# Mixing the values of a cross-attention block: one float32 product in place of three products of rounded halves

### What does this kernel compute?

```python
h = layernorm(x)                                   # (4, 1024, 256)
q = (h @ Wq + bq).reshape(b, sq, 16, 64)
k = (ctx @ Wk + bk).reshape(b, 77, 16, 64)
v = (ctx @ Wv + bv).reshape(b, 77, 16, 64)
scores = einsum('bqhd,bkhd->bhqk', q, k) / 8.0
attn = softmax(scores, axis=-1)
out = einsum('bhqk,bkhd->bqhd', attn, v).reshape(b, sq, 1024)
out = out @ Wo + bo + h
x = x + tanh(g_xattn) * (normalise(out) * ln_gamma + ln_beta)
h = bit_linear(layernorm(x), w1)                   # rows quantised to 8 bits, ternary weights
h = silu(depthwise_conv1d(h, conv_w, conv_b))
x = x + tanh(g_ffn) * bit_linear(h, w2)
```

### What does the change do?

The transposed probabilities are copied from the bank as float32 (`pT_sb`) and the folded values too (`vo_sb`); each of the ten products of a row tile is one float32 product of these. VectorE's subtractions for probabilities and folded values are gone; those for the rows (`xT_lo`) and the folded keys stay, with a counter of their own (`x_lo`). The mixing and the transpositions now wait for ScalarE's copy (`t_hi`), and the fold for whichever engine copied the tile.

```diff
         qk_lo = sb("qk_lo", [P, ND, HK], f32r)
-        vo_hi = sb("vo_hi", [P, NKT, D], f32r)
-        vo_lo = sb("vo_lo", [P, NKT, D], f32r)
+        vo_sb = sb("vo_sb", [P, NKT, D])
         k_blk = sb("k_blk", [P, NJ, PAIR])
         v_blk = sb("v_blk", [P, NV, PAIR + 2 * P])
         kT = sb("kT", [P, B, NJ, NK])
@@ -120,8 +119,7 @@
         wqT = sb("wqT", [P, NJ, 1 + D])
         wo_sb = sb("wo_sb", [P, NJ, D])
         E = sb("E", [P, 2, NKT * P])
-        pT_hi = sb("pT_hi", [P, NKT, P], f32r)
-        pT_lo = sb("pT_lo", [P, NKT, P], f32r)
+        pT_sb = sb("pT_sb", [P, NKT, P])
         y = sb("y", [P, 3, D])
...
                 T_USE[use] = len(T_USE)
         NU = len(T_USE)
+        USE_AT = sorted(T_USE, key=T_USE.get)
...
+        def fold_done(eng, b, n):
+
+            if n >= VO_ACT:
+                wait(eng, vo_act, b, n - VO_ACT, NFOLD - VO_ACT)
+            else:
+                wait(eng, fold_lo, b, n, VO_ACT)
 
...
                     k0, nk = CHUNKS[c]
-                    t_high(("p", t, c), pT_hi[:, k0:k0 + nk, :].rearrange("p k r -> p (k r)"))
+                    t_high(("p", t, c), pT_sb[:, k0:k0 + nk, :].rearrange("p k r -> p (k r)"))
...
                     if n >= VO_ACT:
-                        nc.scalar.activation(vo_hi[:, FOLDS[n][1], :], fold_bank(n)[:, 0:D], ACT.Copy).then_inc(vo_high_act, 1)
+                        nc.scalar.activation(vo_sb[:, FOLDS[n][1], :], fold_bank(n)[:, 0:D], ACT.Copy).then_inc(vo_act, 1)
...
-                def t_low(use, hi, lo):
-                    n = T_USE[use]
+                def x_low(t):
+                    n = T_USE["x", t]
+                    wait(dve, scores_done, b, 3 * (t - 2) + 2, 3 * NT)
                     wait(dve, t_hi, b, n, NU)
-                    nc.vector.tensor_tensor(lo, pT[n % 2][:, 0:lo.shape[1]], hi.bitcast(f32), ALU.subtract)\
-                        .then_inc(t_lo, 1)
-
-                def x_low(t):
-                    wait(dve, scores_done, b, 3 * (t - 2) + 2, 3 * NT)
-                    t_low(("x", t), xT_hi[:, t % 2, :, :].rearrange("p m r -> p (m r)"),
-                          xT_lo[:, t % 2, :, :].rearrange("p m r -> p (m r)"))
-
-                def p_low(t, c):
-                    k0, nk = CHUNKS[c]
-                    wait(dve, mixed_chunk, b, 3 * (t - 1) + c, 3 * NT)
-                    t_low(("p", t, c), pT_hi[:, k0:k0 + nk, :].rearrange("p k r -> p (k r)"),
-                          pT_lo[:, k0:k0 + nk, :].rearrange("p k r -> p (k r)"))
+                    nc.vector.tensor_tensor(xT_lo[:, t % 2, :, :].rearrange("p m r -> p (m r)"), pT[n % 2][:, 0:ND * P],
+                                            xT_hi[:, t % 2, :, :].rearrange("p m r -> p (m r)").bitcast(f32),
+                                            ALU.subtract).then_inc(x_lo, 1)
 
                 def fold_low(n):
                     what, i, m = FOLDS[n]
@@ -932,12 +928,7 @@
 
                         if n < VO_ACT:
                             wait(dve, fold_filled, b, n, NFOLD)
-                            nc.vector.tensor_copy(vo_hi[:, i, :], bank[:, 0:D]).then_inc(vo_high, 1)
-                            wait(dve, vo_high, b, i, VO_ACT - NQ)
-                        else:
-                            wait(dve, vo_high_act, b, n - VO_ACT, NFOLD - VO_ACT)
-                        nc.vector.tensor_tensor(vo_lo[:, i, :], bank[:, 0:D], vo_hi[:, i, :].bitcast(f32),
-                                                ALU.subtract).then_inc(fold_lo, 1)
+                            nc.vector.tensor_copy(vo_sb[:, i, :], bank[:, 0:D]).then_inc(fold_lo, 1)
                         return
                     wait(dve, fold_hi, b, n, NQ)
...
                         right(2 * s - 2)
-                    if attend and s == NT:
-                        p_low(NT - 1, 2)
                     hidden_part(0)
...
-                        if 1 <= s < NT:
-                            p_low(s - 1, 2)
                         if 1 <= s < NT - 1:
                             x_low(s + 1)
...
                         if 1 <= s <= NT:
                             y_rows(s - 1)
-                        if s < NT:
-                            p_low(s, 0)
-                            p_low(s, 1)
                         if s == 0 and not first:
                             x_rows(1)
...
                 def bank_free(use):
                     n = T_USE[use]
-                    wait(pe, t_lo, b, n - 2, NU)
+                    if n >= 2:
+                        before = USE_AT[n - 2]
+                        if before[0] == "x":
+                            wait(pe, x_lo, b, before[1], NT)
+                        else:
+                            wait(pe, t_hi, b, n - 2, NU)
                     return pT[n % 2]
...
                 def scores(t, g):
                     if g == 0:
-                        wait(pe, t_lo, b, T_USE["x", t], NU)
+                        wait(pe, x_lo, b, t, NT)
...
                 def mixed(t, c):
-                    wait(pe, t_lo, b, T_USE["p", t, c], NU)
+                    wait(pe, t_hi, b, T_USE["p", t, c], NU)
                     if c == 0:
                         wait(pe, y_ready, b, t - 1, NT)
                     k0, nk = CHUNKS[c]
                     for k in range(nk):
-                        terms = [(pT_hi, vo_hi), (pT_hi, vo_lo), (pT_lo, vo_hi)]
-                        for i, (p_, v_) in enumerate(terms):
-                            last = nc.tensor.matmul(pO[:, 0:D], p_[:, k0 + k, :], v_[:, k0 + k, :],
-                                                    start=(k0 + k == 0 and i == 0),
-                                                    stop=(k0 + k == NKT - 1 and i == 2))
+                        last = nc.tensor.matmul(pO[:, 0:D], pT_sb[:, k0 + k, :], vo_sb[:, k0 + k, :],
+                                                start=(k0 + k == 0), stop=(k0 + k == NKT - 1))
                     last.then_inc(mixed_chunk, 1)
```

More of the change, by code:

```diff
@@ L233, in flamingo_gated_block @@
         fold_hi = sem("fold_hi")
-        vo_high = sem("vo_high")
-        vo_high_act = sem("vo_high_act")
+        vo_act = sem("vo_ready_act")
         fold_lo = sem("fold_lo")
@@ L243, in flamingo_gated_block @@
         t_hi = sem("t_hi")
-        t_lo = sem("t_lo")
+        x_lo = sem("x_lo")
         scores_done = sem("scores_done")
@@ L1325, in fold_keys @@
                     wait(pe, exp_done, b - 1, 3 * NT - 1, 3 * NT)
-                    wait(pe, t_lo, b - 1, NU - 1, NU)
+                    wait(pe, t_hi, b - 1, NU - 1, NU)
+                    wait(pe, x_lo, b - 1, NT - 1, NT)
                     wait(pe, y_ready, b - 1, NT - 1, NT)
@@ L1332, in fold_keys @@
                         if n >= NB:
-                            wait(pe, fold_lo, b, n - NB, NFOLD)
+                            fold_done(pe, b, n - NB)
                         bank = fold_bank(n)
@@ L1341, in fold_values @@
                 def fold_values():
-                    wait(pe, t_lo, b, T_USE["x", 1], NU)
+                    wait(pe, x_lo, b, 1, NT)
                     for n in range(NQ, NFOLD):
@@ L1347, in fold_values @@
                         i = FOLDS[n][1]
-                        wait(pe, fold_lo, b, n - 3, NFOLD)
+                        fold_done(pe, b, n - 3)
                         bank = fold_bank(n)
@@ L1360, in fold_values @@
                         u_transposed(1)
-                    wait(pe, fold_lo, b, NFOLD - 1, NFOLD)
+                    fold_done(pe, b, VO_ACT - 1)
+                    fold_done(pe, b, NFOLD - 1)
                 def bank_free(use):
                     n = T_USE[use]
-                    wait(pe, t_lo, b, n - 2, NU)
+                    if n >= 2:
[4 more added lines that the diff above has]
+                            wait(pe, t_hi, b, n - 2, NU)
                     return pT[n % 2]
@@ L1462, in turn @@
                     fold_keys()
-                    wait(pe, fold_lo, b, 0, NFOLD)
+                    fold_done(pe, b, 0)
                     x_transposed(0)
-                    wait(pe, fold_lo, b, 1, NFOLD)
+                    fold_done(pe, b, 1)
                     x_transposed(1)
-                    wait(pe, fold_lo, b, NQ - 1, NFOLD)
+                    fold_done(pe, b, NQ - 1)
                 else:
                     wait(pe, exp_done, b - 1, 3 * NT - 1, 3 * NT)
-                    wait(pe, t_lo, b - 1, NU - 1, NU)
+                    wait(pe, t_hi, b - 1, NU - 1, NU)
+                    wait(pe, x_lo, b - 1, NT - 1, NT)
                     wait(pe, y_ready, b - 1, NT - 1, NT)
```

### What does the profiler show before the change?

The page is one execution under the profiler, slowest core; times in us unless marked ns, Lnnn a source line. Parts: engine busy times, 40 slices in busy tenths (PEclk is TensorE's granted clock), DMA queues, the critical chain, the costliest instruction groups (busy, mean ns, idle before and its releaser), DMA issues.

```text
span 695.3 us, 10821 instructions
## 1 busy us (share of the span) xinstructions
PE 537.5 (77%) x2991; PEld 452.8 (65%) x2991; DVE 540.7 (78%) x1164; ACT 421.4 (61%) x1498; POOL 311.9 (45%) x351
## 2 busy tenths in 40 slices
PE   5878787877899976876899976678999777648335
PEld 3677676766687865865788865656888657535223
DVE  1376676566889999868889998858799998867977
ACT  1355565465798743756798842558788734647414
POOL 2021436461357763662257843842368733940011
PEclk9989997896999987888999988868999977858756
DMA  7500000011000000121000000030000000010001
GB/s 272 170 2 1 0 2 1 1 30 62 0 2 1 2 1 0 32 89 34 0 0 0 1 0 31 0 123 1 0 0 0 0 0 1 0 61 0 0 0 61
DMA packets 14687, 17.14 MB, mean 25 GB/s; under 512 B 1491, under 2 KB 13610, under 8 KB 14634
## 3 DMA queue, kind: packets, MB, share of 16 engines
q1 hardware_dynamic: 14633, 16.60, 7.1%
HBM read 12.41 MB, written 4.19 MB: 24 GB/s over the span
## 4 chain that ended last, share of the span: by engine, by line
issue 25%; DVE 22%; ACT 18%; POOL 18%; PE 14%; DMA 1%; DVEq 1%; POOLq 0%; SPq 0%; ACTq 0%
ACT E L670 10%; POOL E L510 7%; POOL zmax L496 3%; DVE Z L1053 2%; PE pS L1457 2%; DVE zmax L1079 2%; POOL y_rstd L514 2%; DVE Z L1100 2%; DVE Z L1061 2%; POOL y L523 2%; ACT Z L685 2%; POOL y L521 2%; ACT Z L706 1%; DVE pT_lo L914 1%; DVE stats L961 1%
## 5 line engine op out<-in xcount | busy, mean ns | idle before, releaser
L670 ACT ACTIVATE E<-pS,smax 128x77 f32<-128x77 f32 x512 | 159.5, 369 | 55.5 <-DVE smax L989 55.4
L510 POOL TENSOR_TENSOR E<-E,srec 128x462 f32<-128x462 f32 (+1 forms) x96 | 88.0, 921 | 176.7 <-DVE srec L995 176.6
L670 ACT ACTIVATION_READ_ACCUMULATOR E<-pS,smax 128x1 f32 x512 | 128.3, 251 | 0.0
L1405 PE MATMUL pO<-vo_hi,pT_hi 128*128 128x256 f32 x320 | 95.7, 299 | 12.7 <-DVE pT_lo L914 12.6
L1405 PE MATMUL pO<-vo_lo,pT_hi 128*128 128x256 f32 x320 | 93.3, 292 | 0.0
L1405 PE MATMUL pO<-vo_hi,pT_lo 128*128 128x256 f32 x320 | 93.0, 291 | 0.0
L614 ACT ACTIVATE pT_hi<-pT 128x512 fp32r<-128x512 f32 (+1 forms) x96 | 50.8, 541 | 67.9 <-PE pT L1380 67.3
L1394 PE MATMUL pS<-qk_hi,xT_hi 128*128 128x462 f32 (+1 forms) x192 | 80.0, 421 | 3.2 <-DVE xT_lo L914 3.2
L1380 PE MATMUL pT<-ident,E 128*128 128x128 f32 x320 | 59.0, 311 | 26.0 <-POOL E L510 22.9
L1405 PEld LDWEIGHTS pO<-vo_hi,pT_hi 128*128 128x128 f32 x320 | 63.5, 198 | 16.5 <-DVE pT_lo L914 16.0
L1394 PE MATMUL pS<-qk_lo,xT_hi 128*128 128x462 f32 (+1 forms) x192 | 73.2, 385 | 0.0
(11 more groups left out here) (203 smaller groups left out, 1297.0 us busy)
## 6 DMA issues: line engine op xcount, KB each, us to landing
X<-in_x SPq DMA_DIRECT2D x8, 512.0 KB, 3.6
out<-X SPq DMA_DIRECT2D x8, 512.0 KB, 2.9
E<-in_x SPq DMA_DIRECT2D x3, 512.0 KB, 3.5
Z<-in_L_xattn_Wk SPq DMA_DIRECT2D x1, 1024.0 KB, 5.7
Z<-in_L_xattn_Wv SPq DMA_DIRECT2D x1, 1024.0 KB, 6.5
Z<-in_L_xattn_Wq SPq DMA_DIRECT2D x1, 1024.0 KB, 8.7
wo_sb<-in_L_xattn_Wo SPq DMA_DIRECT2D x1, 1024.0 KB, 6.6
Z<-in_L_ffn_w SPq DMA_DIRECT2D x1, 1024.0 KB, 7.3
```

Source lines behind the costliest of these rows:

```text
L510: pool.tensor_tensor(e, e, r, ALU.mult).then_inc(probs_ready, 1)
L670: last = nc.scalar.activation(E[:, t % 2, h * NK:(h + 1) * NK], pS[:, g, at:at + NK], ACT.Exp, bias=smax[:, t % 2, h:h + 1], accum_out=ssu ...
L1405: last = nc.tensor.matmul(pO[:, 0:D], p_[:, k0 + k, :], v_[:, k0 + k, :], start=(k0 + k == 0 and i == 0), stop=(k0 + k == NKT - 1 and i == 2))
```

### What were the times without the change?

| | before |
|---|---|
| time, median of 3 runs | 696.46 us (696.02 to 696.94) |
| the profiled execution's own time, and its span | 697.09 us, 695.3 us |
| mean granted clock of TensorE | 0.869 of full speed |
| TensorE (PE) busy | 537.5 us (77%) |
| VectorE (DVE) busy | 540.7 us (78%) |
| ScalarE (ACT) busy | 421.4 us (61%) |
| GpSimd (POOL) busy | 311.9 us (45%) |
| products of the mixing (line 1405) | 3 x 320 records, 95.7 + 93.3 + 93.0 us busy |
| float32 products of the value fold (line 1354) | 96 + 40 records for 68 products in the code, 389 ns each |

### What did the forecast say?

No engine was taken to bound the kernel alone. Gains of 18 us late in the samples, 1 us in the first sample, 1 us from shorter folds and nothing beside the hidden layer made 20 us: 677 us, between 664 and 692.

### What happened to the run time?

Change in run time: -2.6%.

The kernel after took 677.98 us (677.14 to 679.42) beside 696.24 us for the kernel before on the same chip: 0.974 of its time, with an interval of 0.9718 to 0.9763, or 18 us less.

What follows compares the result with a forecast made beforehand.

Steps and rivals of the forecast that it cites:

- The total: Whole kernel: 20 us gained together, to 677 us.
- The direction: Whole kernel: faster, chance 0.87; each row tile trades 1.7 us of VectorE for 1.0 us of TensorE.
- The later parts of the samples: Late in a sample's attention, where VectorE has least room: five row tiles in each of three samples gain 18 us.
- the share: Late in a sample: 1.2 us of the 1.7 us that VectorE saves per row tile taken as gain.
- The count: Row tiles counted: five late in each of three samples, four beside the hidden layer.
- The first sample: Eight row tiles, subtraction in the chain but products costing nearly as much: 1 us gained in all.
- Beside the hidden layer: Four tiles bring TensorE to about 54 of 54 us; vanished waits pay for the products, no gain counted.
- The price of a product: Mixing on TensorE: 0.46 us a float32 product against 0.36 for three rounded, 1.0 us more a row tile.
- The way to the other side: Whole kernel: TensorE limits everywhere, 32 us paid, only 27 us of subtractions on the path: 701 us; slower had chance 0.09.

### Why the sum came out and its parts did not

In what follows the first sample runs from its first fold to its eighth row tile; of the other three, the part beside the hidden layer runs from the first to the fourth row tile, and the later part from the fourth to the eighth.

**The outcome and its main cause.** The kernel went from 696.24 to 677.98 us mainly because VectorE no longer makes the rests of the probabilities, 55.4 us of work in its queue. With work of that length put back on VectorE, waiting for nothing and waited for by nothing, the kernel took 0.9939 of the time before instead of 0.974: 13.9 of the 18.1 us were lost again. The smaller cause is the wait: with VectorE made to wait for ScalarE's copy of each chunk, and no work, the kernel took 0.9807, a loss of 4.7 us by the ratios, of which 3.6 show in the first sample and none in the second. That 13.9 and 4.7 add up to about the gain does not show that nothing else acts. In the first sample, from the first to the eighth row tile, 4.5 us were gained (78.6 to 74.1), and the work put back alone loses 3.5 of them and the wait alone 2.9, so there the two overlap; and the 2.2 us gained before its first row tile (22.4 to 20.2) are not lost with the work and are lost to 0.6 with the wait (20.2 and 20.8). There the folded values' subtractions went too, which no run put back alone. In the folds of the other samples they show no gain, as the work for the probabilities alone took back the 2.6 us. Nor did a run put back alone the waits of the mixing and the banks for VectorE: in the second sample they are worth nothing, as its stretches were back at their length before without them; in the first they may have a share of the 3.2 us that the work left (101.0 to 97.8). A higher clock is not the cause: with the work put back TensorE's mean granted clock was 0.888, for 0.886 after, and the time was lost all the same.

**The total.** Forecast were 677 us and a gain of 20 us; measured were 677.98 us, and 19.9 us between the profiled spans. The direction, that VectorE's freed time is worth more than the longer products, held. The parts of the sum did not: that the total came out so near is luck, as one part was 10 us too large and the others together 10 us too small.

**The later parts of the samples: forecast 18 us, measured 7.7 us.** The step that failed is the share: of 1.7 us a row tile, 1.2 were taken as gain because VectorE has the least room there (49.87 of 57 us); measured are 7.7 us for twelve row tiles, 0.64 us each. The count was too large as well: five row tiles there and four beside the hidden layer are nine of a sample's eight. A high busy share says that an engine has little room, not that every microsecond taken from it shortens the stretch. VectorE's waits in the later part of the second sample (us in all, times, longest) show what took over. Before:

```profile
DVE y L1015 <- POOL y_rstd L514: 0.8, 2, 0.4
...
DVE smax L989 <- PE pS L1394: 0.7, 2, 0.4
```

After:

```profile
DVE smax L980 <- PE pS L1385: 4.0, 6, 1.1
DVE y L1006 <- POOL y_rstd L519: 3.1, 2, 2.7
```

VectorE is busy 6.5 us less there, and 4.2 of them turned into idle time. At the maximum it now comes early and waits for TensorE's scores, 4.0 us for 0.7. The longer wait for GpSimd at the normalised rows (3.1 us for 0.8) is no freed time: before, an addition of VectorE just ahead of it took 3.23 us, after 1.21, and with the work put back VectorE waits there as long, though the stretch is 55.7 us. These rows show the addition before and after, and the wait with the work put back:

```profile
245.36 3.23 DVE L1067 SCALAR_TENSOR_TENSOR Z<-arena,Z 128x1024 f32<-128x1024 f32 x1
...
236.85 1.21 DVE L1058 SCALAR_TENSOR_TENSOR Z<-arena,Z 128x1024 f32<-128x1024 f32 x1
...
244.86 1.04 DVE L1014 TENSOR_SCALAR y<-y,y_mv,y_rstd 128x256 f32<-128x256 f32 x1 [2.65 <-POOL y_rstd L522]
```

That the 2.3 us that stayed are VectorE's work and not the wait is shown by the two runs: with the work alone this stretch was 55.7 us (55.9 before, 53.6 after), with the wait alone 53.2 us.

**The first sample: forecast 1 us, measured 6.7 us.** Here the step that failed held the products' cost against the subtraction's, one for one. (The stretch it read for this sample, 62 to 169 us, also ran past the eighth row tile, at 150.8 us.) With the products alone exchanged the first sample took 101.2 us, 101.0 before: the products cost nothing there. With the subtractions gone they cost 1.7 us (94.3 us, and 92.6 with rounded products in their place). So most of the gain stayed; of its 6.7 us the work put back alone loses 3.5 and the wait alone 3.6, in part the same ones. VectorE's timeline shows the wait. Before, it stands for the copy, subtracts, and only then sums the weights (`wsum`); the mixed rows' statistics and variance were made by 73.1 us:

```profile
73.29 0.69 DVE L914 TENSOR_TENSOR pT_lo<-pT,pT_hi 128x512 fp32r<-128x512 f32 x1 [0.22 <-ACT pT_hi L614]
74.61 0.69 DVE L914 TENSOR_TENSOR pT_lo<-pT,pT_hi 128x512 fp32r<-128x512 f32 x1 [0.63 <-ACT pT_hi L614]
75.22 2.27 DVE L866 TENSOR_REDUCE wsum<-X 128x1 f32<-128x2048 f32 x1
```

After, the sum follows the statistics at once and is made while TensorE computes the next row tile's scores:

```profile
71.13 0.15 DVE L1000 TENSOR_SCALAR y_var<-y_mv 128x1 f32<-128x1 f32 x1
71.20 2.27 DVE L871 TENSOR_REDUCE wsum<-X 128x1 f32<-128x2048 f32 x1
```

So in this sample VectorE, though busy only 67 of 101 us, was in the path, by its order and by its work.

**Beside the hidden layer: forecast nothing, measured 0.68 us in each of three samples, 2.0 us in all.** The reading was near: TensorE, busy 36.68 of 39.20 us, became busy 38.52 of 38.60 and is the limit there. VectorE's 4.3 us less work in that stretch of the second sample is worth 0.6 us, and 1.3 with rounded products in place of the float32 ones (37.90 us).

**The price of a product: forecast 0.46 us and 1.0 us more for a row tile, measured 0.43 and 0.7 us.** The eight float32 records that the forecast read, of the fold in the second sample, took 1.99 us, and the same eight take 1.99 after; eight of the mixing in a row take 1.89. So the price was read where the records stood a little apart. The Trainium skill says on the page "FP8 and Floating Point Precision" (section "TensorE Precision Notes") that a true float32 product takes four passes through the array. The trace is close to that, if a rounded product is one pass: 0.43 us against 0.12 us, 3.6 times.

**The way to the other side: TensorE as the limit everywhere and 701 us.** The price that the forecast charged, 32 us over the kernel, is not what the time paid. By the distances of the starts at the upper clock TensorE's work grew by 32 x 0.7 = 23 us (by its busy time 19 us: 538.1 in the kernel after, 519.1 with rounded products in their place); with the subtractions standing it cost nothing (0.9998 of the time before, 0.9977 to 1.0019), and with them gone 4.8 us (rounded products in their place gave 0.9671). Its idle time before was larger than its growth: in the first sample 101.0 - 83.9 = 17.1 us for 8 x 0.7 = 5.6, and in the later part of the second 12.4 us for 2.8; only beside the hidden layer, with 2.5 us for 2.1, was there hardly any.

### What carries over to other kernels?

A stretch with one engine at 90% and the next at 78% need not have a single bound: of time taken from the busiest one, count only what the next engine in the chain leaves, and look for that engine in the waits before adding up. An instruction in an ordered queue can cost twice, by its length and by what stands behind its wait; work of the same length that waits for nothing, and the same wait with no work, tell the two apart. More work on an engine that often stands still can be free, so charge it in full only where that engine is already full.

### What did the hardware show that was not expected?

More work on TensorE came with a somewhat higher clock. With the products alone exchanged the time was the same, and the mean granted clock was 0.891 to 0.899 in ten executions, for 0.875 to 0.895 in sixteen of the kernel before beside them; the 0.881 to 0.886 of the kernel after, in four, lie within that range. In the later part it went from 0.79 to 0.91 in the second sample, stayed at 0.85 in the third and went from 0.82 to 0.85 in the fourth. In the kernel after, all records of the mixing ran at the upper of the two levels (2.4 GHz), as their shortest, median and longest show (ns), while some of the rounded ones before took up to 583 ns:

```profile
L1394 PE MATMUL pO<-vo_sb,pT_sb x640: 377/379/382, 65.5 to 575.9; 128*128 128x256 f32 x160
```

```profile
L1405 PE MATMUL pO<-vo_hi,pT_hi x320: 276/281/583, 65.5 to 598.3; 128*128 128x256 f32 x160
```

It is not the longer products alone that did this: with the subtractions and their waits gone and rounded products in place, the longest record of the mixing took 384 ns, and with the float32 products beside the subtractions 634. So part of what made the longer products free may be the clock; how much was not separated from the filling of the waits. The Trainium skill's page "TensorE: Matmul & The Clock Gate" (section "What's actually happening") puts it that the throttled level is the default and activity releases it. The higher clock with the products alone exchanged agrees.

VectorE's addition in the later part (`Z<-arena`) and an addition of GpSimd on tiles of the same size met in three places of each kernel, and the one that began second took longer. Before, VectorE's began 0.25 us after GpSimd's and they took 3.23 and 2.40 us; after, it began 0.04 us ahead, and they took 1.21 and 3.38. So 2.0 of VectorE's busy time there was no work of its own.
